# A graph layer and a binned feed-forward on one core: permutes ahead of sums in the slots of the projections

### What does this kernel compute?

```python
# x: 2500 x 512 f32; src, dst, edge_type_8: 80000 edges, dst sorted; R = 8 relations
y = layernorm(x)
h_self = y @ W_self.T + b_self
H_all = einsum('rod,nd->rno', W_rel, y) + b_rel[:, None, :]      # 16 projections
msg_to_heads = H_all[rel, tails]                                 # 80000 rows gathered
msg_to_tails = H_all[rel + R, heads]                             # 80000 rows gathered
agg = segment_sum(msg_to_heads, heads) + segment_sum(msg_to_tails, tails)
x = x + relu(h_self + agg)
# then: each row of layernorm(x) times the one of 8 matrices W[k] that the bin of its
# first element selects, added to x
```

### Which lines change?

In each of slots 0 to 319 TensorE, after the projection, first permutes the slot's groups and then sums the slot's entries; before, it was the other way round. The loop over the later slots, below it, has had this order and is left as it is. No other engine's program is changed.

```diff
             for t in range(2 * TILES):
                 project(t)
...
                 between_tiles(t)
+                for blk, i in slot_groups(t):
+                    permute(blk, i)
                 for e in slot_entries(t):
                     sum_entry(e)
-                for blk, i in slot_groups(t):
-                    permute(blk, i)
             for t in range(2 * TILES, LAST_SLOT):
```

### What does the profiler show before the change?

One profiled execution on the slowest core, in us unless ns is written; L12 is line 12 of the kernel. 1 busy time (PEld: TensorE's weight loads), 2 busy tenths in 40 slices (PEclk: granted clock), 3 DMA queues, 4 the chain that ended last, 5 costly groups with the idle time before them and its releaser, 6 DMA issues.

```text
span 2475.4 us, 43758 instructions
## 1 busy us (share of the span) xinstructions
PE 2039.5 (82%) x9500; PEld 947.5 (38%) x9500; DVE 1802.3 (73%) x4147; ACT 1004.5 (41%) x2131; POOL 1315.4 (53%) x1336
## 2 busy tenths in 40 slices
PE   3699989999999999989999987888777666656178
PEld 2344445444444444444444443333222222222044
DVE  6567887987777777777788867878888555455742
ACT  5555556545554544544345423424334100000242
POOL 1000000006766666666777757777777777777264
PEclk9999999999999999999999999999999888688579
DMA  9333223337777777777888866676767777776664
GB/s 345 115 119 116 102 95 107 109 123 233 249 226 244 232 229 232 227 223 216 265 264 260 252 200 203 201 208 186 206 202 203 237 223 234 222 232 203 223 227 150
DMA packets 213807, 503.94 MB, mean 204 GB/s; under 512 B 29382, under 2 KB 62150, under 8 KB 213571
## 3 DMA queue, kind: packets, MB, share of 16 engines
q0 software_dynamic: 106432, 348.09, 47.2%
q10 hardware_dynamic: 86256, 113.01, 12.9%
q1 hardware_dynamic: 20882, 40.08, 4.6%
HBM read 401.57 MB, written 101.71 MB: 203 GB/s over the span
## 4 chain that ended last, share of the span: by engine, by line
PE 47%; POOL 19%; DVE 15%; issue 10%; ACT 3%; DMA 3%; DVEq 1%; ACTq 1%; SPq 1%; POOLq 0%
POOL gath L416 19%; PE bank L702 15%; PE bank L667 8%; PE bank L668 8%; PE bank L669 8%; PE bank L681 4%; DVE trow L1093 3%; DVE gath L923 2%; DVE acc L1087 1%; DVE gath L930 1%; DVE ohc L1054 1%; DVE mov L1059 1%; ACT trow L526 1%; DMA gath<-table,gidx 1%; DVE ohr L1051 1%
## 5 line engine op out<-in xcount | busy, mean ns | idle before, releaser
L416 POOL DMA_INDIRECT gath<-table,gidx x1252 | 1227.3, 980 | 1002.9 <-DMA table<-trow 521.8
L702 PE MATMUL bank<-gath,oh 128*128 x3112 | 827.2, 404 | 255.1 <-SPq L354 150.5
L1087 DVE SCALAR_TENSOR_TENSOR acc<-bank,ex,acc 128x512 f32 x778 | 583.6, 750 | 253.1 <-PE bank L702 197.4
L702 PEld LDWEIGHTS bank<-gath,oh 128*128 128x128 f16 x3112 | 313.4, 101 | 705.7 <-issue 497.1
L667 PE MATMUL bank<-big 128*128 128x512 f16 x1360 | 519.2, 382 | 1.6 <-DVE big L1040 1.6
L668 PE MATMUL bank<-big 128*128 128x512 f16 x1360 | 518.8, 381 | 0.0
L669 PE MATMUL bank<-big 128*128 128x512 f16 x1360 | 518.6, 381 | 0.0
L519 ACT ACTIVATE bank<-bias,ex 128x512 f32<-128x512 f32 x340 | 234.5, 690 | 338.9 <-DVE trow L1093 235.7
L526 ACT ACTIVATE trow<-bank 128x512 f16<-128x512 f32 x320 | 188.7, 590 | 274.7 <-PE bank L669 271.8
L1093 DVE SCALAR_TENSOR_TENSOR trow<-bank,trow 128x512 f16<-128x512 f32 x320 | 219.7, 687 | 103.2 <-ACT trow L526 99.3
L540 ACT ACTIVATE mov<-ohc,big 128x156 f16<-128x156 f16 (+1 forms) x626 | 213.9, 413 | 196.6 <-DVE ohc L1054 196.1
(11 more groups left out here) (205 smaller groups left out, 1197.4 us busy)
## 6 DMA issues: line engine op xcount, KB each, us to landing
table<-trow ACTq DMA_DIRECT2D x320, 256.0 KB, 2.3
gath<-table,gidx POOLq DMA_INDIRECT x1252, 3.9
big<-in_L_gnn_W_rel SPq DMA_DIRECT2D x16, 1024.0 KB, 7.0
wstage<-in_L_gnn_W_rel ACTq DMA_DIRECT2D x60, 256.0 KB, 3.1
big<-in_L_ffn_W ACTq DMA_DIRECT2D x8, 1024.0 KB, 5.6
ffn_rows<-acc SPq DMA_DIRECT2D x20, 256.0 KB, 2.0
ffn_rows<-trow SPq DMA_DIRECT2D x20, 256.0 KB, 2.0
gath<-in_x SPq DMA_DIRECT2D x19, 256.0 KB, 2.9
```

The costliest lines, as they stand in the source:

```text
L416: pool.indirect_dma_start(out=gath[:, v * 2 * D:(v + 1) * 2 * D], out_offset=None, in_=table[d].ap(), in_offset=bass.IndirectOffsetOnAxis( ...
L702: mm = nc.tensor.matmul(ps, oh[:, e % HOTS, v * P:(v + 1) * P], gath[:, bass.ds(rows_at + (2 * v + h) * D, D)], start=(v == 0 and h == 0), ...
L1087: V.scalar_tensor_tensor(out=tile, in0=ag[e % 3][:, :], scalar=agg_scale, in1=tile, op0=ALU.mult, op1=ALU.add).then_inc(agg_read, 1)
```

### What were the times without the change?

| what | value |
|---|---|
| median of three runs | 2477.42 us (2474.92 to 2479.7) |
| the profiled execution | 2477.21 us, span 2475.4 us |
| TensorE (PE) busy | 2039.5 us, 82% |
| VectorE (DVE) busy | 1802.3 us, 73% |
| GpSimd (POOL) busy | 1315.4 us, 53% |
| ScalarE (ACT) busy | 1004.5 us, 41% |
| mean granted TensorE clock | 0.945 |
| waits of L1051 (one-hots of a group) for L681 (permute) | 72.2 us |

### What was predicted before the run?

The prediction took TensorE as the bound from 570 to 1300 us; about 27 of its 44.9 us idle (22 two-group slots at an estimated 1.2 us) would go, taking 2477.4 to 2450 us, range 2434 to 2468.

### Did it help?

Faster: a run takes 2.4% less time than it did.

| | before | after |
|---|---|---|
| median | 2477.89 us (2474.92 to 2479.7, 4 runs) | 2419.11 us (2414.78 to 2420.94, 4 runs) |
| profiled execution | 2477.21 us, span 2475.4 us | 2414.78 us, span 2413.0 us |

The kernel became 58.8 us faster; the ratio is 0.976 with a 95% interval of 0.9747 to 0.9774. The forecast was 2450 us, in a range of 2434 to 2468. The direction held; the gain was twice the one forecast.

A forecast was written before the change was run, and what follows sets the result against it.

The forecast's parts named there:

- where the time is: Slots with sums, 570 to 1200 us: TensorE is the bound, and only its 44.9 us of idle time can be won.
- it reaches the end: Second direction, 1500 to 2200 us: 537 GpSimd gathers fill 682 of 700 us, so what is saved earlier reaches the end.
- the wait goes: VectorE's one-hot writing: nearly all of 72.2 us in 41 waits for permuting matmuls vanishes, as permutes end about 2 us earlier.
- Sums that end later: 157 slots with sums: ends 0.7 us later; losing 0.1 us each makes about 2493 us; slower by over 0.2%: chance 0.03.
- how much idle there was: TensorE from 570 to 1200 us: busy 585.08 of 630 us, leaving 44.9 us of idle time to win.
- the share of it that the wait caused: TensorE's idle in 22 slots with two groups: about 27 of 44.9 us won, at an estimated 1.2 us per slot.
- waits for SyncE's count of pairs: Within TensorE's idle from 570 to 1200 us: 17.2 us are waits for pairs that SyncE counts, and stay.

### Why was the prediction right in its direction and wrong in its size?

The forecast was 2450 us, 27 us less than before, in a range of 2434 to 2468 us.

**The cause.** Before, permutes stood behind a slot's sums, and VectorE may write a group's one-hots only after the permute of the group two before. In slots with two groups, and the ones beside them, that held VectorE for 72.2 us in 41 waits; its adds and its one-hots for sums came late, and TensorE, which bounds this stage, stood for 59.4 us in 93 gaps from 570 to 1200 us. With permutes first these waits are 5.3 us and the gaps 3.8 us, and the kernel takes 58.8 us less (2477.89 to 2419.11). With the old order but a third set of buffers, which takes away the same wait, it took 2420.23 us; with the new order and the wait put back, 2467.91 us. The wait is the cause, shown from both sides: it accounts for 48.8 of the 58.8 us whatever the order, and for the other 10.0 us while permutes stand behind the sums.

**Right: where the time is.** The forecast took TensorE for the bound, and its idle time between 570 and 1200 us for what can be won. The gain arose between the first sum (576.68 and 575.75 us) and the last stored row (1475.39 and 1416.49 us), 58.0 us, and from 1200 to 1300 us TensorE was full in both kernels.

**Right: it reaches the end.** The last stored row came 58.9 us earlier and the median fell by 58.8 us. The later stage, where GpSimd did 537 gathers in 700 us before and 538 after, neither gave it back nor added to it beyond what runs scatter.

**Right: the wait goes.** "Nearly all" of VectorE's 72.2 us was to vanish; 5.3 us are left. Sums that end later delayed nothing: VectorE's adds waited 3.5 us for sums before and 2.8 us after. (The forecast put them 0.7 us later, the shown length of a permute of four matmuls; by starts it is 0.53 us, 798.72 to 799.25 us.)

**Wrong: how much idle there was.** The forecast took the stretch less busy time, 630 less 585.08 us, as TensorE's idle time: 44.9 us. By the starts of the matmuls it is 59.4 us. A matmul is shown as 0.38 us and the next can start 0.2155 us after it, so each of the 93 gaps hides 0.165 us behind the end of the last matmul, 15.3 us in all. The forecast took 44.9 us for the most that could be won, so its range ended at 2434 us, above the 2419.11 us measured. The Trainium skill says in "Perfetto Trace Analysis", section "Summary: the profiler window per engine type", that the end of a TensorE instruction is estimated; the overlap of 0.165 us here agrees with that. Gaps should be read from start to start.

**Wrong: the share of it that the wait caused.** This is the step that failed: 22 slots with two groups at an estimated 1.2 us, given as about 27 us (22 times 1.2 is 26.4). Measured, it is 55.6 us (59.4 less 3.8), 2.5 us for each of these slots. 27 us is close to what the profile names as TensorE's waits for VectorE and for issue there (13.5, 6.3 and 7.7 us), and leaves out what follows them. After one stall the later sums of the slot also come late: of the 93 gaps 69, with 38.7 of the 59.4 us, lie between two sums, 0.49 us each in the median. Some 9 us of that are further waits for an add or a one-hot; the other 29 us or so are such followers.

**Wrong: 17.2 us were put aside as waits for SyncE's count of pairs, which would stay.** They fell to 2.1 us. The profile names SyncE as their releaser, and it names it wrongly. SyncE counts pair i + 3 only after it has given back the place of pair i, and it does that when the sums of pair i are done. In 61 of 71 gaps between two sums (counted matmul by matmul, over 0.1 us) its count came 0.12 us after the shown end of the sum before, for a pair two beyond the one that the next sum needs: the count followed from the sum before and held nothing. Only one sum in this stretch, the second of all (578.70 us), really waited for it. And when TensorE's reads of the rows' places and its address arithmetic were moved ahead of the projections, 50 of the 51 waits left the sums, and gaps of 25.3 us opened ahead of projections instead; the total stayed at 57.2 us and the time at 2476.4 us.

These gaps are TensorE's own instruction stream: a sum needs a register read, address arithmetic and three waits before its matmuls, about 1.34 us from sum to sum (796.70 to 798.04 us) when it has no lead, as against 0.86 us when it has. TensorE's sequencer shows it instruction by instruction. For the sum at 798.04 us the register read starts at 797.12 and takes 0.31 us, arithmetic follows at 797.49 (0.15 us), the wait instruction at 797.78 (0.05 us), and more arithmetic at 797.88 (0.10 us): 0.92 us in a row from the read to the first matmul. In 47 of the 71 gaps, 22.5 us of them, the time from the end of the read to the sum's first matmul is this same 0.61 us, the shortest that occurs in any, so no wait is in it. A projection of twelve matmuls gives a lead, and a stall takes it: in the changed kernel, for the sums that follow another without a gap, the read starts 2.27 us ahead of the sum's first matmul in the median, and there it costs nothing. The Trainium skill gives TensorE a queue 64 instructions deep ("Advanced Engine Details and Errata", section "Engine Queue Depths"). Such a queue can be filled behind a projection and runs empty in a stall, which agrees with three sums in one unbroken block after, and with 69 gaps of 0.49 us in the median between sums before; the depth itself no run here shows.

**Not weighed: VectorE's own work.** After the change a group takes VectorE 1.25 us (798.75 to 800.00 us) and an add 0.97 us (803.36 to 804.32), so a slot with two groups and three sums takes it nearly 7 us, by an estimate from these rows and from 0.6 us for the low half and 0.3 us for each one-hot of a sum; TensorE needs 6.2 us for such a slot. This did not become the next limit. The slots around it leave VectorE time, and once it no longer had to wait it worked ahead: TensorE's remaining gaps are 3.8 us of 630.

**What stays open.** That the reads moved ahead of the projections saved nothing is measured. Why the idle there came out nearly as long as between the sums is not shown. Nor was the changed order tried together with a third set of buffers, where nothing of the wait is left.

### What carries over to other kernels?

Where an engine that isn't the bound may only refill a buffer once the bounding engine has used it, issue that use as early as its inputs allow, or give the buffer one more set: either was worth the same here, 2419.11 and 2420.23 us. Size such a stall by the starts of the bound engine's instructions, and add the gaps that follow in its train: here the waits that named the late engine were 19.8 us, and all that went was 55.6 us. A short, nearly constant gap (0.45 to 0.5 us) in front of work with register reads, right behind a stall, is likely the engine's own instruction stream, whatever releaser the profile names. A signal that always comes a fixed time after the piece of work before (here 0.12 us) may be its consequence, and not what the next one waits for. Moving the reads did not help here while the stall remained.

### What was not expected of the hardware?

TensorE's lead over its own matmuls is a thing of value that one stall spends. With it, three sums in a row started 0.86 us apart although each has a register read and address arithmetic; without it they started 1.34 us apart. From the end of the register read to the first matmul there was 0.61 us even where no semaphore was late. Reading the same registers ahead of the projection did not shorten the whole: gaps of 38.7 us between sums became 10.6 us there and 25.3 us ahead of projections.
